# A two-layer attention and FFN kernel: the mLSTM stage reads transposed inputs that the gate stage keeps, and its work is laid out anew over the engines

### What is the reference?

```python
# x + _L1_xattn_ref(_layernorm(x), ctx, ctx); q = layernorm(x), k = v = ctx, 8 heads of 32
ifg = jnp.concatenate([q, k, v], axis=-1)
ig = (ifg @ igate_w.T + igate_b).T
fg = (ifg @ fgate_w.T + fgate_b).T
log_f = jax.nn.log_sigmoid(fg)
cs = jnp.cumsum(log_f, axis=1)
log_D = where(tril, cs[:, :, None] - cs[:, None, :], -inf) + ig[:, None, :]
max_log_D = jnp.max(log_D, axis=-1, keepdims=True)
D_mat = jnp.exp(log_D - max_log_D)
C = jnp.einsum('hsd,htd->hst', qh, kh) / np.sqrt(DH) * D_mat
normalizer = jnp.maximum(jnp.abs(C.sum(axis=-1, keepdims=True)), jnp.exp(-max_log_D))
h = jnp.einsum('hst,htd->hsd', C / (normalizer + EPS), vh)       # back to (S, D)
return (h - h.mean(-1)) / jnp.sqrt(h.var(-1) + LN_EPS) * ln_scale
```

### What does the change do?

The gate stage keeps the transposed inputs of all eight batches in SBUF (its scratch tensors now share room with other ones), and the mLSTM stage reads them there; its own norms, transposes and copies are gone, and the factor for the head size moves into the weighing. The gate exponents have two PSUM banks. The three filler products are dropped. The state is kept in compact form (2 x 33 a partition), and GpSimd multiplies it out to 2 x 132 for the product. The norm of the heads goes to ScalarE (one pass), then GpSimd (scale, and the sum with x) two batches later; for the last three batches it stays on VectorE. The values of the first batch are laid out by GpSimd in the gate stage. TensorE's and VectorE's order within a chunk is new.

```diff
...
+        m.xT = sb("xT", [P, B, 2 * DC, S])
+        m.vals = sb("vals", [P, 2, NJ, NH, DH + 1])
+        m.own = sb("own", [P, NH // 2, DH + 1])
...
-        xn = sb("g_xn", [P, 2, TB, D])
-        xT = sb("g_xT", [P, 2, 2 * DC, S])
+        xn = m.vals[:].rearrange("p a b c d -> p (a b c d)")[:, 0:2 * TB * D].rearrange("p (a t d) -> p a t d", a=2, d=D)
+        xT = m.xT
...
+        both = sb("g_both", [2 * BH, S])
+        ig, fg = both[0:BH], both
+        raw = sb("w2_raw", [P, 2 * IB * D + DC * INNER])
+        quant = raw[0:BH, 0:4 * S].rearrange("p (k s) -> p k s", s=S)
+        low, soft = raw[:, 0:S], raw[:, S:2 * S]
+        logf, cs, top, neg = (raw[0:BH, n * S:(n + 1) * S] for n in range(4, 8))
...
             def store(b):
-                wait(dve, product, b - 1)
                 for k in range(DC, 2 * DC):
                     wait(dve, turned, 2 * DC * b + k + 1)
-                    nc.vector.tensor_copy(xT[:, b % 2, k, :], ps_t[k][:].rearrange("p t d -> p (t d)")).then_inc(copied, 1)
+                    nc.vector.tensor_copy(xT[:, b, k, :], ps_t[k][:].rearrange("p t d -> p (t d)")).then_inc(copied, 1)
...
+            pool.wait_ge(turned, 2 * DC * B - DC)
+            c.link(nc.gpsimd.memset(m.vals[:], 1.0))
+            c.link(nc.gpsimd.tensor_copy(m.vals[:, 0, :, :, 0:DH].rearrange("p j h d -> p (j h) d"),
+                                         m.c_sb[:, 0:TB, :].rearrange("p j (h d) -> p (j h) d", d=DH)))
...
+        state = sb("state", [P, NJ - 1, 2, W])
+        wide = sb("wide", [P, NJ - 1, 2, HW])
...
+            def widen(t, j):
+
+                wait(pool, states, t.times(NS_, STATES_AT[j]))
+                wait(pool, olds, t.times(NJ - 1, j - 2))
+                nc.gpsimd.tensor_tensor(wide[:, j].rearrange("p k (g w) -> p k g w", w=W),
+                                        state[:, j].unsqueeze(2).broadcast_to([P, 2, HH, W]),
+                                        own[:].unsqueeze(1).broadcast_to([P, 2, HH, W]), ALU.mult).then_inc(widened, 1)
...
+            def scale_heads(t):
+
+                here = heads[:, t.slot]
+                wait(pool, heads_normed, t.times(NJ, NJ))
+                nc.gpsimd.tensor_tensor(here, here, m.ln_scale[:].unsqueeze(1).broadcast_to([P, NJ, D]), ALU.mult).then_inc(heads_scaled, 1)
+
+            def add_heads(t):
+
+                here = heads[:, t.slot]
+                xs = m.x_sb[:, bass.ds(t.times(TB), TB), :]
+                wait(pool, heads_scaled, t.times(1, 1))
+                nc.gpsimd.tensor_tensor(xs, xs, here, ALU.add).then_inc(x_added, 1)
...
             def step(t):
+                done = t.plus(-2)
+                if t.inside():
+                    widen(t, 0)
+                if done.inside() and not late(done):
+                    scale_heads(done)
+                if t.inside():
+                    widen(t, 1)
+                if done.inside() and not late(done):
+                    add_heads(done)
+                if t.plus(-1).inside():
+                    root(t.plus(-1))
+                if t.inside():
+                    widen(t, 2)
                 if t.plus(1).inside():
                     lay_keys(t.plus(1))
...
-                nc.scalar.activation(xn[:, k, :], m.x_sb[:, n, :], ACT.Identity, bias=m.nmr[:, bass.ds(n, 1)],
-                                     scale=m.rstd[:, bass.ds(n, 1)]).then_inc(normed, 1)
...
-                nc.scalar.activation(cn[:], m.c_sb[:, bass.ds(t.times(TB), TB), :], ACT.Copy).then_inc(placed, 1)
...
-                                     cn[:].rearrange("p j (h d) -> p (j h) d", d=DH), ACT.Copy).then_inc(placed, 1)
...
-                nc.scalar.activation(xT[:, t.slot, k, :], turn_bank(t, k).rearrange("p t d -> p (t d)"), ACT.Copy,
-                                     scale=DH ** -0.5 if k < DC else 1.0).then_inc(stored, 1)
...
+            def norm_heads(t, j):
+
+                wait(act, tails, t.times(TAILS, TAILS))
+                here = heads[:, t.slot, j, :]
+                nc.scalar.activation(here, here, ACT.Identity, bias=cw[:, t.slot, 8, j:j + 1],
+                                     scale=cw[:, t.slot, 0, j:j + 1]).then_inc(heads_normed, 1)
...
+                    if u == 7 and nxt.inside() and not first(nxt):
+                        place_values(nxt)
+                    if u in (2, 3) and done.inside() and not late(done):
+                        norm_heads(done, 2 * u - 4)
+                        norm_heads(done, 2 * u - 3)
...
-                nc.vector.tensor_tensor(pair[:, u % 4], ps_s[:, :, u % 2 * P:(u % 2 + 1) * P], gate_sb[:, u % 2], ALU.mult).then_inc(paired, 1)
+                nc.vector.scalar_tensor_tensor(pair[:, u % 4], ps_s[:, :, u % 2 * P:(u % 2 + 1) * P], DH ** -0.5,
+                                               gate_sb[:, u % 2], ALU.mult, ALU.mult).then_inc(paired, 1)
...
-                dst = fresh if j else state[:, 0]
-                nc.vector.tensor_tensor(dst[:].rearrange("p k (g w) -> p k g w", w=W) if j else dst.rearrange("p k (g w) -> p k g w", w=W),
-                                        ps_new.unsqueeze(2).broadcast_to([P, 2, HH, W]),
-                                        own[:].unsqueeze(1).broadcast_to([P, 2, HH, W]), ALU.mult).then_inc(states, 1)
-                if j:
-                    wait(dve, states, t.times(NS_, STATE_AT[j][0]))
-                    for k in range(2):
-                        nc.vector.scalar_tensor_tensor(state[:, j, k, :], state[:, j - 1, k, :], m.decay[:, k, bass.ds(t.turns(1, 2, B // 2 * t.slot), 1), j],
-                                                       fresh[:, k, :], ALU.mult, ALU.add).then_inc(states, 1)
+                wait(dve, widened, t.times(NJ - 1, j + 1 - (NJ - 1)))
+                if j == 0:
+                    nc.vector.tensor_copy(state[:, 0], ps_new).then_inc(states, 1)
+                    return
+                wait(dve, states, t.times(NS_, STATES_AT[j - 1]))
+                for k in range(2):
+                    nc.vector.scalar_tensor_tensor(state[:, j, k, :], state[:, j - 1, k, :], m.decay[:, k, bass.ds(t.turns(1, 2, B // 2 * t.slot), 1), j],
+                                                   ps_new[:, k, :], ALU.mult, ALU.add).then_inc(states, 1)
...
-                for j in range(NJ):
-                    ops.append((20, lambda j=j: V.scalar_tensor_tensor(heads[:, j, :], heads[:, j, :], cw[:, 2, j:j + 1], m.ln_scale[:],
-                                                                       ALU.subtract, ALU.mult)))
-                for j in range(NJ):
-                    ops.append((21 + j, lambda j=j: V.scalar_tensor_tensor(xs[j], heads[:, j, :], cw[:, 0, j:j + 1], xs[j],
-                                                                           ALU.mult, ALU.add)))
...
+            def stats(t, lo, hi):
+                if lo < hi:
+                    wait(dve, x_added, t.times(1, 1))
+                for j in range(lo, hi):
+                    nc.vector.bn_stats(m.stats[:, t.times(TB, j), :], m.x_sb[:, t.times(TB, j), :]).then_inc(x_stats, 1)
...
             def step(t):
-                before = t.plus(-1)
-                for u in range(NU):
-
-                    if isinstance(t.it, int) and t.n == B - 1 and u == 0:
-                        dve.wait_ge(tails, TAILS * EARLY)
+                before, done = t.plus(-1), t.plus(-2)
+                cut = LATE_CUT if late(before) else TAIL_CUT
...
+                        weigh(t, 2 * j)
+                        weigh(t, 2 * j + 1)
+                        if j < NJ - 1:
+                            add_state(t, j)
+                        if j:
+                            take_old(t, j)
+                    if static(t) and t.n == B - 1 and j:
+                        input_top(nc, dve, m, 2 * j - 2)
+                        input_top(nc, dve, m, 2 * j - 1)
+                    if done.inside() and not late(done):
+                        stats(done, *STATS_CUT[j])
+                    if before.inside():
+                        tail(before, cut[j], cut[j + 1])
+                        if late(before) and j >= 2:
+                            late_heads(before, j - 2)
+                    if t.inside():
+                        take_inner(t, j)
...
-                wait(pe, gates_done, t.times(NU, 2 * j))
-                for i in range(KEEP):
-                    nc.tensor.matmul(ps_g[:], m.ident16[:], m.mask_kq[:].unsqueeze(1).broadcast_to([P, HH, P]), start=True, stop=True)
...
-                wait(pe, gates_done, t.times(NU, u))
-                o = ps_g
+                wait(pe, gates_done, t.times(NU, u - 1))
+                o = ps_g[u % 2]
...
-                before, nxt = t.plus(-1), t.plus(1)
                 for j in range(NJ):
-                    if t.inside():
-                        score(t, j)
-                        gate(t, 2 * j)
-                    if nxt.inside():
-                        turn(nxt, j)
-                    if j and t.inside():
```

(166 more changed lines are left out.)

98 lines of the change are left out of this document (38 added, 60 removed).

### What does the profiler show before the change?

The page is one execution under the profiler, slowest core; times in us unless marked ns, Lnnn a source line. Parts: engine busy times, 40 slices in busy tenths (PEclk is TensorE's granted clock), DMA queues, the critical chain, the costliest instruction groups (busy, mean ns, idle before and its releaser), DMA issues. The chain is left out here.

```text
span 1024.9 us, 21208 instructions
## 1 busy us (share of the span) xinstructions
PE 818.8 (80%) x6879; PEld 504.0 (49%) x6900; DVE 786.4 (77%) x1546; ACT 658.8 (64%) x1212; POOL 328.7 (32%) x347
## 2 busy tenths in 40 slices
PE   0479999999999986689898799498988887258756
PEld 0235555555555543355555565366766665223233
DVE  6848888888789985577888765448678887869978
ACT  4158888888887766656564363765455557278784
POOL 5465767676767211444444300101111100000000
PEclk9959999999999998999999979699799996679979
DMA  9434455535343400000000020000000000000013
GB/s 316 120 58 97 103 125 116 121 81 107 82 102 90 86 2 1 1 1 1 1 0 1 4 87 1 1 1 2 2 2 0 0 2 1 1 1 0 1 42 123
DMA packets 103707, 48.24 MB, mean 47 GB/s; under 512 B 75464, under 2 KB 98632, under 8 KB 103640
## 3 DMA queue, kind: packets, MB, share of 16 engines
q1 hardware_dynamic: 37592, 43.20, 14.7%
q10 hardware_dynamic: 66048, 4.20, 4.3%
HBM read 34.26 MB, written 12.58 MB: 46 GB/s over the span
## 5 line engine op out<-in xcount | busy, mean ns | idle before, releaser
L616 ACT ACTIVATE probs<-ps_exp,tile_scale 128x512 f32<-128x512 f32 x320 | 209.3, 682 | 68.9 <-PE ps_exp L693 66.9
L403 DVE TENSOR_REDUCE rowmax<-ps_max 128x2 f32<-128x256 f32 (+3 forms) x256 | 205.9, 815 | 51.7 <-PE ps_max L675 50.8
L674 PE MATMUL ps_max<-ks,qs 66*128 66x384 f16 (+3 forms) x512 | 133.8, 314 | 44.4 <-DMA qs<-zeros 26.0
L692 PE MATMUL ps_exp<-qs,ks 66*128 66x384 f16 (+3 forms) x512 | 136.3, 306 | 8.8 <-ACT probs L616 8.5
L1676 ACT ACTIVATE gate_sb<-c_g,a_t 128x128 f32<-128x128 f32 x256 | 73.2, 374 | 81.7 <-PE c_g L1872 81.4
L1189 POOL TENSOR_TENSOR square<-relu 128x512 f32<-128x512 f32 x64 | 77.3, 1211 | 98.1 <-ACT relu L1153 93.7
L675 PE MATMUL ps_max<-mask_qk,ident 128*128 128x128 bf16 x512 | 106.7, 227 | 0.0
L693 PE MATMUL ps_exp<-mask_kq,ident 128*128 128x128 bf16 x512 | 97.4, 222 | 0.0
L692 PEld LDWEIGHTS ps_exp<-qs,ks 66*128 66x128 f16 x512 | 50.5, 99 | 86.6 <-ACT probs L616 49.6
L706 PE MATMUL ps_out<-probs,vs 128*32 128x512 f32 (+3 forms) x1024 | 89.7, 445 | 0.9 <-ACT probs L616 0.9
L674 PEld LDWEIGHTS ps_max<-ks,qs 66*128 66x128 f16 x512 | 51.2, 101 | 78.2 <-issue 30.0
(11 more groups left out here) (351 smaller groups left out, 1877.3 us busy)
## 6 DMA issues: line engine op xcount, KB each, us to landing
scratch<-parts SPq DMA_DIRECT2D x128, 64.0 KB, 2.3
qs<-scratch SPq DMA_DIRECT2D x64, 128.0 KB
ks<-scratch SPq DMA_DIRECT2D x64, 128.0 KB
c_sb<-in_ctx SPq DMA_DIRECT2D x8, 512.0 KB, 8.8
x_sb<-in_x SPq DMA_DIRECT2D x8, 512.0 KB, 8.8
vs<-in_ctx ACTq DMA_DIRECT2D x32, 128.0 KB, 3.1
out<-x_sb SPq DMA_DIRECT2D x8, 512.0 KB, 2.9
qs<-maxparts SPq DMA_DIRECT2D x64, 4.0 KB, 1.7
```

Of the source, the lines that this page charges most:

```text
L403: nc.vector.tensor_reduce(rowmax[:, t.slot2, :].rearrange("p (g i) -> p g i", i=QB)[:, 2 * h:2 * h + 2, i], ps_max[n % 2][:, :, 0:P * (i + ...
L616: nc.scalar.activation(probs[:, prob_slot(t, e), :], ps_exp[e % 2][:], ACT.Exp, scale=tile_scale[:, t.slot:t.slot + 1]).then_inc(exp_done, 1)
L674: nc.tensor.matmul(o, qs[:, t.slot, g, P * i:P * (i + 1)], ks[:, t.slot, g, 0:P * (i + 1)], start=True, stop=False)
L692: nc.tensor.matmul(o, ks[:, t.slot, g, P * j:P * (j + 1)], qs[:, t.slot, g, P * j:POS], start=True, stop=False)
```

### How long did it take before?

| what | before |
|---|---|
| median of 3 runs | 1025.71 us (1024.53 to 1028.13) |
| the profiled execution, its own time | 1026.66 us |
| its span in the profile | 1024.9 us, mean granted TensorE clock 0.917 |
| busy over the span, TensorE / VectorE / ScalarE / GpSimd | 818.8 / 786.4 / 658.8 / 328.7 us |
| mLSTM scores, first and last start | 665.3 and 870.8 us |
| 695 to 845 us, ScalarE: copies to xT / norms to xn / copies to cn | 14.1 / 11.2 / 5.5 us |
| 695 to 845 us, TensorE: transposes of normalised x, idle of the score products' weight loads behind VectorE | 7.1 / 19.5 us |
| 695 to 845 us, VectorE: x += heads / widening the new state (fresh, first) / decayed state sums | 10.5 / 5.1 + 2.2 / 7.5 us |

### What did the forecast say?

The prediction took TensorE, in program order, to bound the mLSTM stage. Eight batches save about 40 us and the earlier first score 6, with 6 taken back for clock: 1025.7 - 46 + 6, about 986 us, range 968 to 1006.

### What happened to the run time?

Faster: a run takes 5.6% less time than it did.

The changed kernel is faster: the ratio to the kernel before is 0.9435, 95% interval 0.9382 to 0.9489, which is about 967 us against 1025.14 (median of 4). Its four executions took 967.65, 969.74, 1003.37 and 1009.97 us (median 986.56), at a mean granted clock of 0.912, 0.924, 0.870 and 0.863; the ratio leaves the last two out. The profiled execution took 967.65 us, span 965.9 us.

What follows compares the result with a forecast made beforehand.

Steps and rivals of the forecast that it cites:

- the pace: mLSTM stage: TensorE's work, busy 22.05 of 25 us, sets the time; 5.9 us a batch leaves it, about 16.2 remain.
- relief of VectorE: mLSTM stage: two passes over heads and x and wide state arithmetic leave VectorE, about 5.3 us a batch of 20.
- 20 us a batch: mLSTM stage after the change: estimated batch time, with small gaps on TensorE and VectorE; eight batches save about 40 us.
- the pace before: mLSTM stage of the kernel before: GpSimd's root, once a batch, comes 6 times in 150 us, so about 25 us.
- I take back 6 us for lower clock.: TensorE's clock, 0.78 and 0.98 in two stretches with fillers, would be lower without them: 6 us added to the time.
- The opening: Start of the mLSTM stage: the first score needs no norm, turn and copy there, so starts some 6 us earlier.
- GpSimd's contention: mLSTM stage: GpSimd's two 1024-element passes and three widenings a batch slow VectorE; 1 us a batch set aside.

### Why the prediction had the direction right and the size and mechanism wrong

The forecast was 986 us in a range of 968 to 1006; by the ratio the kernel takes about 967 us, just below the range and 58 less than before, where 40 were forecast. The step that failed is the pace: that TensorE's sum of work set the time of a chunk in the kernel before. The main cause of the gain is the new order on TensorE: gate products are issued one chunk ahead, so that the weighing of a score no longer waits for exponentials (37.6 us from first to last score before, 1.6 after), nor TensorE's next score for the weighing. With this order alone undone, and the same work on every engine, the kernel took 1038.3 us, 1.018 times the kernel before. The order is not all that the gain needs, as the relief of VectorE below shows; the new order with the old work on the engines, and the compact state by itself, were not tried. That the median of all four executions of the changed kernel, 986.6 us, is the number that was forecast is luck: two took 968 and 970 us, two 1003 and 1010.

- "TensorE, in program order, sets the pace", so its work removed is time removed. This step failed. TensorE's busy share of 88% hid a loop of waits, and the fillers lay inside the pauses. They were to bring 28 of the 40 us (20.8 us per 150, over the 205.5 us of the stage). Taken from the kernel before alone, they made it 32 us slower (1059.8 against 1027.5), as the granted clock fell from 0.917 to 0.857, and a chunk at full clock was no shorter (5.45 and 6.10 us from score to score in the two seen, against a median of 5.88). Taking away norms, transposes and copies alone, with the old order kept, gave 1042.0 us, also slower than before. What shortened the chunk was the opened loop: at full clock 5.88 us from score to score before, 4.29 after.
- "20 us a batch", against 25 before. The estimate for after was near: 160.0 us over 31 chunks is 20.6 a batch. But it came out by luck: at full clock four chunks take 17 us (mean 4.26 each), near the 16.2 us of work that was counted on TensorE, and a lower clock makes up the rest, where the prediction had small gaps. Mis-sized was the pace before: six roots in 150 us was read as 25, but 205.5 us over 31 chunks is 26.5. So the stage gave 45.5 instead of 40.
- "I take back 6 us for lower clock." The lower clock came, also in the profiled execution of 967.65 us: from first to last score it was 0.84 against 0.90 before. But the 160.0 us above hold its cost already, so nothing was to be taken back beyond 20 us a batch. In two of the four executions the clock was lower still and the time 1003 and 1010 us, so the worry was sound and its size, there, 35 to 42 us. The Trainium skill, TensorE: Matmul & The Clock Gate, section "A second HAM failure mode: psum-queue depth-cycling", says that frequent very short pauses between groups of matmuls make the clock go back and forth between its two levels; the trace with gate products in their own chunk agrees, with pauses of at most 1.6 us behind VectorE from 660 to 850 us and a clock of 0.50 to 0.76 in every 20 us.
- Relief of VectorE was rightly counted in, but how it acts was not seen. With the head norms back on VectorE for all batches the kernel took 1003.2 us. Between two scores at full clock it was nearly as fast as the changed kernel (4.36 us); but four times VectorE's work on the heads stood ahead of a weighing, TensorE paused for 2.8 to 3.0 us, and the clock fell to half behind the pause. Over the scores it was 0.70.
- The opening: 6 us forecast, 6.9 measured.
- GpSimd's contention, 1 us a batch set aside, was small in most batches: a 4-element operation behind its key products took 0.51 us, the next 0.16. Once it was not. GpSimd's sum with x held a 4-element VectorE operation for 2.27 us, VectorE came late to the weighing, TensorE paused for 2.25 us, and from 780 to 805 us the clock was 0.50:

```profile
771.44 2.36 POOL L1648 TENSOR_TENSOR x_sb<-x_sb,heads 128x1024 f32<-128x1024 f32 x1
771.55 2.27 DVE L1778 SCALAR_TENSOR_TENSOR cw<-cw 128x4 f32<-128x4 f32 x1
...
774.56 1.28 DVE L1723 SCALAR_TENSOR_TENSOR pair<-c_s,gate_sb 128x512 f32<-128x512 f32 x2
...
775.29 1.08 PE L1891 MATMUL c_in<-vals,pair 128*128 128x33 f32 x8 [2.25 <-DVE pair L1723]
```

The stretch at a clock of 0.74 also follows a pause of TensorE behind GpSimd, of 0.87 us for the widened state; a like pause of 0.67 us was followed by no fall, so what that pause alone did is not shown.

- Not in the sum at all: 7.2 us ahead of the mLSTM stage. Of these 4.2 lie in the gate stage. Before, GpSimd's copy of the selector (4096 elements, 3.59 us) started just ahead of a 4-element VectorE operation, which then lasted 3.55 us and held up the square root that ScalarE's next norms stood behind. In the changed kernel GpSimd first builds a mask, 1.1 us, and the copy comes too late to block that operation; it blocks a later one, for 2.73 us. The timeline before, then after:

```profile
588.26 3.59 POOL L1439 COPY select<-one_row 96x4096 bf16<-96x4096 bf16 x1
588.31 3.55 DVE L149 TENSOR_TENSOR lnw<-stats 128x4 f32<-128x4 f32 x1
...
592.10 0.30 ACT L176 ACTIVATE lnw<-lnw,eps_t 128x4 f32<-128x4 f32 x1 [2.41 <-DVE lnw L150]
```

```profile
585.24 0.17 DVE L149 TENSOR_TENSOR lnw<-stats 128x4 f32<-128x4 f32 x1
...
586.32 3.59 POOL L1446 COPY select<-one_row 96x4096 bf16<-96x4096 bf16 x1
586.60 0.28 ACT L176 ACTIVATE lnw<-lnw,eps_t 128x4 f32<-128x4 f32 x1
...
587.20 2.73 DVE L161 SCALAR_TENSOR_TENSOR lnw<-lnw,rstd 128x4 f32<-128x4 f32 x1
```

The Trainium skill, SBUF — State Buffer, section "SBUF: two separate sides", calls the port pair that GpSimd and VectorE share an exclusive lock, held for a whole instruction; the trace agrees, as the blocked operation ends within 0.01 us of the copy.

This shift explains 1.2 of the 4.2 us at most. The kernel before without its fillers has the same gate stage and the same blocked operation (3.55 us), and went through the stage in 63.3 us, against 66.3 in the kernel before and 62.1 in the changed one. The 3.0 us between the first two are clock: the second group of transposes starts 5.7 us behind the first in both, but takes 1.94 us in the kernel before and 1.07 without the fillers. Before, then without fillers:

```profile
595.47 1.94 PE L1502 MATMUL g_t<-ident,g_xn 128*128 128x128 f32 x8 [2.05 <-ACT g_xT L1461]
```

```profile
599.83 1.07 PE L1502 MATMUL g_t<-ident,g_xn 128*128 128x128 f32 x8 [2.05 <-ACT g_xT L1461]
```

Why the clock rose sooner in the one than in the other stays open. So does the reason of the 3.0 us still earlier, in stages that the change leaves alone: the first transpose came at 589.75 us in the kernel before and at 594.11 in the same kernel without its fillers, whose program up to there is the same.

Together: the traces differ by 59.0 us, 19 more than forecast. Of these 5.5 are the pace before, 6 the clock taken off a second time, 7.2 lie ahead of the stage, and 0.3 are the opening and the end.

### What carries over to other kernels?

A high busy share does not say that an engine sets the pace: follow one period of the loop in the timeline, and see whether the work that you mean to remove ends before something that the engine waits for anyway. If so, its removal saves nothing, and on TensorE it can cost much, as the clock may fall (32 us here); first open the loop (issue what feeds a wait one period ahead, with a buffer of its own), then remove work. Take a period from first to last occurrence divided by the count, never from a count in a round stretch.

### What did the runs show of the hardware that was not expected?

Short pauses were enough for the lower clock level (1.2 GHz): with the gate products in their own chunk TensorE waited for VectorE by 1.6 us at most each time from 660 to 850 us, and the clock was 0.50 to 0.76 in every 20 us. Being busy at that level did not end it: with the heads on VectorE, TensorE was busy for 20.00 of 20 us at a clock of 0.50. With the filler products put back into the changed kernel the clock was 1.00 from 660 to 780 us, and they cost 6.2 us between first and last score, where at full clock alone they lengthen the 31 chunks by 14. In the kernel before, taking them away cost 32 us.

A GpSimd pass of 2.36 us held a VectorE operation on 4 elements, which otherwise takes 0.16 us, for 2.27 us, and by way of the weighing TensorE paused for 2.25 us behind it.
